# Cross-attention on eight cores: casts two units ahead, first keys in quarters, one load queue, and the last copies on two engines

## The diff under test

- In the first stage the plan is written anew. `KP` is gone; K of tile 0 is four units of a quarter each, with a bank and a copy each. The splits of c, and x, stand up to two units ahead of the products that use them: `c 1`, x and `c 2` are ahead of the first V unit in the list, `c 3` ahead of the second.
- In a split product the two chunks of high by high come first. In the first stage TensorE waits for the low halves only ahead of the matmuls that use them.
- SP issues all loads, in the order wk 0, c 0, wv 0, c 1, x, c 2, c 3, and the rest as before. ScalarE issues none.
- For the last two heads the second half of the transposed probabilities is copied by VectorE, in place of ScalarE.
- The output product waits for the low half of the PV result only ahead of its matmul with the low half.

```diff
-        plan = [("wk", 0), ("c", 0), ("KP", 0), ("wv", 0), *V(0, 0), ("c", 1), ("K", 0, 0), *V(0, 2), ("x",), ("c", 2),
-                ("KP", 1), *V(0, 4), ("c", 3), ("K", 0, 1), ("X",), ("Q", 0), ("wk", 1), *V(0, 6), ("wv", 1),
+        plan = [("wk", 0), ("c", 0), ("wv", 0), ("K", 0, 0), ("c", 1), ("x",), ("c", 2), *V(0, 0), ("K", 0, 1),
+                ("c", 3), *V(0, 2), ("K", 0, 2), ("X",), *V(0, 4), ("K", 0, 3), ("Q", 0), ("wk", 1), *V(0, 6), ("wv", 1),
...
+        def key_columns(t, i):
+            width = KW if t == 0 else BANK
+            return slice(width * i, width * i + width)
...
-            for i in range(KQ):
-                load_c(i)
+            load_wk(0)
+            load_c(0)
+            load_wv(0)
+            load_c(1)
+            sp.dma_start(x_and_nw[:], x_nw).then_inc(ld_x, 16)
+            load_c(2)
+            load_c(3)
             load_wq(0)
...
-            load_wk(act, 0)
-            load_wv(act, 0)
-            act.dma_start(x_and_nw[:], x_nw).then_inc(ld_x, 16)
...
+                    if t == NT - 1 and half == 1:
+                        continue
                     evacuate(n, probs_T[:, j, :, rows(half)], bank(n).rearrange("p (k q) -> p k q", q=DK))
...
+                elif what == "T" and i[0] >= NH - 2 and i[1] == 1:
+                    h, half = i
+                    n = number("T", h, half)
+                    dve.wait_ge(*ready(n))
+                    nc.vector.tensor_copy(probs_T[:, h % 2, :, rows(half)],
+                                          bank(n).rearrange("p (k q) -> p k q", q=DK)).then_inc(aux_free[BANKS[n]], 1)
...
-            def split_product(dst, lhs, rhs, chunks):
-                terms = [(l, r, c) for c in range(chunks) for l, r in SPLIT]
+            def split_product(dst, lhs, rhs, chunks, need):
+                terms = [(l, r, c) for l, r in ((0, 0), (1, 0), (0, 1)) for c in range(chunks)]
                 for m, (l, r, c) in enumerate(terms):
+                    if c == 0 and (l, r) in need:
+                        for wait in need[l, r]:
+                            pe.wait_ge(*wait)
...
-                    pe.wait_ge(*freed(number("PV", t)))
+                    pe.wait_ge(ctx_hi, t + 1)
...
                     for l, r in SPLIT:
+                        if l == 1:
+                            pe.wait_ge(*freed(number("PV", t)))
...
+                    if t == 0:
+                        need = {(0, 0): [(wk_hi, 1), (c_hi, h + 1)], (1, 0): [(wk_lo[0], 1)], (0, 1): [(c_lo, h + 1)]}
...
+                        if g == 0:
+                            need = {(0, 0): [(c_hi, group + 1), (wv_hi, 1)], (1, 0): [(c_lo, group + 1)],
+                                    (0, 1): [(wv_lo[0], 1)]}
```

More of the change, by code:

```diff
@@ L138, in K @@
         def K(t):
-            return [("K", t, i) for i in range(KH)]
+            return [("K", t, i) for i in range(KH)] if t < NT else []
         def scores(t):
             return [("S", t), *E(2 * t), *K(t + 1), *E(2 * t + 1)]
-        plan = [("wk", 0), ("c", 0), ("KP", 0), ("wv", 0), *V(0, 0), ("c", 1), ("K", 0, 0), *V(0, 2), ("x",), ("c", 2),
-                ("KP", 1), *V(0, 4), ("c", 3), ("K", 0, 1), ("X",), ("Q", 0), ("wk", 1), *V(0, 6), ("wv", 1),
+        plan = [("wk", 0), ("c", 0), ("wv", 0), ("K", 0, 0), ("c", 1), ("x",), ("c", 2), *V(0, 0), ("K", 0, 1),
+                ("c", 3), *V(0, 2), ("K", 0, 2), ("X",), *V(0, 4), ("K", 0, 3), ("Q", 0), ("wk", 1), *V(0, 6), ("wv", 1),
                 *scores(0), ("wk", 2), *V(1, 0, 2),
@@ L155, in cross_attention_program @@
                 *T(5), *scores(6), *V(3, 4, 6), ("PV", 5),
-                *T(6), ("S", 7), *E(14), *E(15), ("O",), ("PV", 6), *T(7), ("OM",), ("PV", 7), ("OL",)]
+                *T(6), *scores(7), ("O",), ("PV", 6), *T(7), ("OM",), ("PV", 7), ("OL",)]
         UNITS = [u for u in plan if u[0] in ("X", "Q", "K", "V", "T", "PV", "O")]
+        KEYS = [u for u in UNITS if u[0] == "K"]
         def number(*unit):
@@ L198, in _, with load_wk, load_wv @@
         def _(sp):
+            def load_wk(i):
+                a, b = WK_GROUPS[i]
+                piece = wk[P * DC * P * a:P * DC * P * b].rearrange("(p m) -> p m", p=P)
+                sp.dma_start(wk_raw[:, a:b].rearrange("p n c m -> p (n c m)"), piece).then_inc(ld_wk[i], 16)
+            def load_wv(i):
+                sp.dma_start(wv_raw[:, i].rearrange("p c m -> p (c m)"), wv[i]).then_inc(ld_wv[i], 16)
             def load_c(i):
@@ L265, in keys_hi @@
                     act.wait_ge(s_ready, 2 * (t - 2) + 2)
-                nc.scalar.copy(k_hl[:, 0, t % 2, cols], bank(n)).then_inc(k_hi, 1)
+                nc.scalar.copy(k_hl[:, 0, t % 2, cols], bank(n)[:, 0:cols.stop - cols.start]).then_inc(k_hi, 1)
             def queries_hi(g):
@@ L332, in keys_lo @@
                 n = number("K", t, h)
-                cols = slice(BANK * h, BANK * h + BANK)
-                dve.wait_ge(k_hi, KH * t + h + 1)
-                lo(k_hl[:, 1, t % 2, cols], bank(n), k_hl[:, 0, t % 2, cols]).then_inc(aux_free[BANKS[n]], 1)
+                cols = key_columns(t, h)
+                dve.wait_ge(k_hi, KEYS.index(("K", t, h)) + 1)
+                lo(k_hl[:, 1, t % 2, cols], bank(n)[:, 0:cols.stop - cols.start],
+                   k_hl[:, 0, t % 2, cols]).then_inc(aux_free[BANKS[n]], 1)
             def queries_lo(g):
@@ L419, in output @@
                 return last
[L421 to L425, removed]
             pe.wait_ge(const, 2)
@@ L449, in _ @@
                     last.then_inc(aux_ready, 1)
[L450 to L456, removed]
                 elif what == "K":
@@ L459, in _ @@
                     if t == 0:
-                        pe.wait_ge(c_lo, KQ // KH * (h + 1))
-                        keys(0, h, 1, 1).then_inc(aux_ready, 1)
-                    else:
-                        pe.wait_ge(wk_lo[group_of(WK_GROUPS, t)], 1)
-                        keys(t, h, 0, KQ // KH).then_inc(aux_ready, 1)
+                        need = {(0, 0): [(wk_hi, 1), (c_hi, h + 1)], (1, 0): [(wk_lo[0], 1)], (0, 1): [(c_lo, h + 1)]}
+                    else:
+                        need = {(0, 0): [(wk_lo[group_of(WK_GROUPS, t)], 1)]}
+                    cols = key_columns(t, h)
+                    pieces = slice(cols.start // KW, cols.stop // KW)
+                    split_product(bank(n)[:, 0:cols.stop - cols.start].rearrange("p (g k) -> p g k", k=KW),
+                                  lambda l, c: wk_hl[:, l, t, c], lambda r, c: c_hl[:, r, pieces, c], DC,
+                                  need).then_inc(aux_ready, 1)
                 elif what == "V":
                     g, first = i
-                    if first == 0:
-                        pe.wait_ge(wv_lo[g], 1)
                     for m in range(2):
                         group, k = divmod(first + m, KW // P)
+                        need = {}
                         if g == 0:
-                            pe.wait_ge(c_lo, group + 1)
+                            need = {(0, 0): [(c_hi, group + 1), (wv_hi, 1)], (1, 0): [(c_lo, group + 1)],
+                                    (0, 1): [(wv_lo[0], 1)]}
+                        elif first == 0:
+                            need = {(0, 0): [(wv_lo[g], 1)]}
                         last = split_product(bank(n)[:, VW * m:VW * m + VW], lambda l, c: c_hl[:, l, group, c, P * k:P * k + P],
-                                             lambda r, c: wv_hl[:, r, g, c], DC)
+                                             lambda r, c: wv_hl[:, r, g, c], DC, need)
                     last.then_inc(aux_ready, 1)
@@ L482, in _ @@
                     for half in range(KH):
-                        pe.wait_ge(*freed(number("K", t, half)))
+                        for unit in KEYS:
+                            if unit[1] == t and key_columns(*unit[1:]).start // BANK == half:
+                                pe.wait_ge(*freed(number(*unit)))
                         for m, (l, r) in enumerate(SPLIT):
```

14 lines of the change are left out of this document (7 added, 7 removed).

## The computation

```python
normed = hidden * rsqrt(mean(hidden ** 2, -1) + 1e-6) * norm_w    # hidden: 2 x 512 x 256
q = heads(normed @ wq)          # 16 heads of 64, wq: 256 x 1024
k = heads(keys @ wk)            # keys: 2 x 1024 x 256
v = heads(keys @ wv)
attn = softmax(q @ k.T)         # per head, 512 x 1024
out = hidden + merge(attn @ v) @ wo      # wo: 1024 x 256, all float32
```

## Baseline

| | us |
|---|---|
| three timed runs | 123.6, 123.69, 124.33 (median 123.69) |
| profiled execution | 124.41 |
| its span on the slowest core (core 6) | 122.6 |
| spans of the eight cores | 119.5 to 122.6 |
| TensorE busy on core 6 | 105.4 (86%) |
| VectorE busy | 59.2 (48%) |
| ScalarE busy | 59.2 (48%) |
| GpSimd busy | 15.0 (12%) |

### Profiler output for the unedited kernel

How to read it: one execution, slowest core, us unless ns; L and a number is a source line. 1 busy time by engine, 2 the same in 40 slices (tenths; PEclk the granted TensorE clock), 3 DMA queues, 4 the chain that set the end, 5 groups by cost and what they waited for, 6 DMA issues and landing times.

```text
span 122.6 us, 2340 instructions; the slowest of 8 cores (119.5 to 122.6 us)
## 1 busy us (share of the span) xinstructions
PE 105.4 (86%) x984; PEld 92.7 (76%) x984; DVE 59.2 (48%) x96; ACT 59.2 (48%) x111; POOL 15.0 (12%) x17
## 2 busy tenths in 40 slices
PE   5856763934999989999999999999999999999861
PEld 5745753933997977987997898799789879889660
DVE  0220223023026966956961992696299169628301
ACT  4323131031044964945927663592676458067710
POOL 2000002000024060050060031007002400000000
PEclk9995555555569999999999999999999999999998
DMA  2989994000000000000000000000000000000001
GB/s 48 261 254 325 354 332 179 0 0 0 5 0 0 0 0 5 0 0 0 8 3 0 0 5 0 0 0 5 0 0 0 5 0 0 5 0 0 0 5 43
DMA packets 2458, 5.65 MB, mean 46 GB/s; under 512 B 272, under 2 KB 784, under 8 KB 2320
## 3 DMA queue, kind: packets, MB, share of 16 engines
q1 hardware_dynamic: 2016, 4.98, 13.0%
q10 hardware_dynamic: 432, 0.53, 1.6%
HBM read 5.37 MB, written 0.13 MB: 45 GB/s over the span
## 4 chain that ended last, share of the span: by engine, by line
PE 75%; issue 16%; ACT 3%; DVE 2%; POOL 1%; POOLq 0%; DVEq 0%; ACTq 0%
PE ps L408 38%; PE ps L513 12%; PE ps L486 10%; PE ps L499 8%; PE ps L447 5%; PE ps L417 2%; ACT probs_T L283 2%; DVE c_hl L329 1%; DVE xnT L378 0%; ACT k_hl L266 0%; ACT v L283 0%; POOL rstd L233 0%; ACT c_hl L288 0%; DVE osb L399 0%; DVE xn L369 0%
## 5 line engine op out<-in xcount | busy, mean ns | idle before, releaser
L408 PE MATMUL ps<-c_hl,wk_hl 128*128 128x512 f32 (+1 forms) x108 | 27.0, 401 | 8.0 <-DVE c_hl L329 8.0
L408 PEld LDWEIGHTS ps<-c_hl,wk_hl 128*128 128x128 f32 x108 | 20.1, 210 | 14.4 <-issue 8.2
L408 PE MATMUL ps<-wv_hl,c_hl 128*128 128x256 f32 x192 | 29.4, 315 | 1.0 <-DVE wv_hl L329 1.0
L408 PEld LDWEIGHTS ps<-wv_hl,c_hl 128*128 128x128 f32 x192 | 28.5, 224 | 1.7 <-DVE wv_hl L329 1.2
L387 DVE TENSOR_REDUCE minus_max<-ps 128x1 f32<-128x1024 f32 x16 | 18.8, 1219 | 18.5 <-PE ps L486 18.5
L278 ACT ACTIVATE probs<-ps,minus_max 128x1024 f32<-128x1024 f32 x16 | 17.9, 1120 | 11.6 <-DVE minus_max L387 11.6
L283 ACT COPY probs_T<-ps 128x512 f32<-128x512 f32 x32 | 16.5, 599 | 4.1 <-PE ps L499 4.0
L513 PE MATMUL ps<-probs_T,v 128*64 128x128 f32 x256 | 16.1, 276 | 0.8 <-ACT probs_T L283 0.8
L513 PEld LDWEIGHTS ps<-probs_T,v 128*64 128x64 f32 x256 | 14.0, 137 | 2.1 <-ACT probs_T L283 0.8
L486 PE MATMUL ps<-k_hl,q_hl 64*128 64x512 f32 x96 | 13.3, 404 | 0.0
L329 DVE TENSOR_TENSOR k_hl<-ps,k_hl 128x512 fp32r<-128x512 f32 x16 | 10.3, 683 | 4.8 <-ACT k_hl L266 4.8
(11 more groups left out here) (35 smaller groups left out, 59.8 us busy)
## 6 DMA issues: line engine op xcount, KB each, us to landing
c_raw<-ctx SPq DMA_DIRECT2D x4, 256.0 KB, 5.8
wq_raw<-wq SPq DMA_DIRECT2D x2, 512.0 KB, 9.6
wo_raw<-wo SPq DMA_DIRECT2D x1, 1024.0 KB, 13.3
wv_raw<-wv SPq DMA_DIRECT2D x3, 256.0 KB, 10.1
wk_raw<-wk SPq DMA_DIRECT2D x2, 384.0 KB, 10.6
wv_raw<-wv ACTq DMA_DIRECT2D x1, 256.0 KB, 5.9
x_and_nw<-x ACTq DMA_DIRECT2D x1, 129.0 KB, 7.7
wk_raw<-wk ACTq DMA_DIRECT2D x1, 128.0 KB, 3.9
```

The costliest lines, as they stand in the source:

```text
L408: last = mm(dst, lhs(l, c), rhs(r, c), start=(m == 0), stop=(m == len(terms) - 1))
```

## Timing with the edit

The kernel now needs 14.1% less time.

The changed kernel takes 106.44 us (median of four runs, 105.95 to 108.21) against 123.77 us for the kernel before: ratio 0.8591, 95% interval 0.855 to 0.8631. A repetition gave 106.41 us, ratio 0.8473 (0.8417 to 0.853). The forecast was 107.1 us, range 104.5 to 112.5.

The account below looks back on a forecast made before the run. Bound by gaps and half clock before the first scores product, by TensorE behind it. First scores product at 20.0 + 86.3 - 1.0 = 105.3 us of span, plus 1.8 around it: 107.1 us, range 104.5 to 112.5.

Parts of the forecast that it names:

- What bounds the kernel: Before the first scores product, idle gaps from cast order and a halved clock, feeding each other; behind it, TensorE.
- Behind the first scores product: From the first scores product to the end: 86.3 us, bound by TensorE, less 1.0 us from the tail.
- The tail's two terms: Last 7 us: sharing the last copies with VectorE gains 0.8 us, the output product's later low-half wait 0.2 us.
- The layout of the first stage: Units laid out at full clock: 5.6 + 11.9 + 0.5 us of waits, first scores product at 18.0 us.
- The sign that the prediction named for itself: First scores product at 18 to 21 us on every core, V units 1.6 us, gaps under 0.5 us from 5.6 us.
- The landing of wv0: First stage: wv0, third in line on SP's queue, lands at 6.0 us; unchanged after its issue, 7.1 us.
- "Part 2: cost 0": All loads on SP's queue: cost 0, bounds -0.5 and +1.5 us.
- The clock's allowance of 2 us: First stage: 2 us added to 18.0 us for a slowest core whose clock goes up late, giving 20.0 us.
- High products first: First stage: units start before the low halves are there, worth 0.3 us at K0 and 0.3 at V0.
- B: Rival: clock stays or falls low in most of the first stage though gaps are gone; 114.1 us, chance 0.17.
- C: Rival: in the first stage casts wait for load landings instead of copies; 112 us, chance 0.08.
- D: Rival: the clock inside the loop drops because all cores are dense from the beginning; 127.4 us, chance 0.03.

Follow-up runs that it names:

- the loads alone: The kernel before with only the loads changed, all on SP's queue in the new order: 124.76 us, against 126.21 us for the kernel before.
- One transfer on the second queue: The changed kernel with c0 and x issued by ScalarE and the other loads by SP: 108.86 us, against 126.21 us for the kernel before.
- the third execution: The changed kernel with nothing altered, run a third time, on another chip: 108.89 us, against 126.88 us for the kernel before.
- tail-alone: The kernel before with only the tail changed, copies shared with VectorE and low-half wait moved: 125.14 us, against 126.88 us for the kernel before.

## Afterwards

### Why the prediction was right, and where it was off

**What bounds the kernel.** Right, and the experiments bear out both halves. Filling the gaps gives back 5.4 us through the clock alone; the order removes all of them but the one ahead of V0 and gives 14.4 us in all. The remaining 9.0 us (29.12 to 20.09) were not measured apart; the gaps come to 8.0 + 1.01 + 1.58 = 10.6 us on core 6.

**Behind the first scores product.** 86.3 - 1.0 = 85.3 us forecast, 85.34 measured on the slowest core. The tail's two terms were 0.8 and 0.2. From the start of the last transposes to the end of PV it took 118.72 - 113.79 = 4.93 us before (first row below) and 100.43 - 96.28 = 4.15 after: 0.78. From there to the end of the last output matmul 1.30 and 1.06: 0.24.

```profile
113.79 1.21 PE L499 MATMUL ps<-ident,probs 64*128 64x64 f32 x32
```

**The layout of the first stage.** The order of events was right, and so was the claim that casts lead from K1 on. The sign that the prediction named for itself was not met in full: gaps ahead of V0 of 0.64 to 1.14 us stand on five of the eight cores where none was to be over 0.5, and S0 is below its 18 us on six of them. That the time came out within 0.7 us of the forecast is partly luck, as terms cancel. TensorE's work was over-priced: I used the busy length of a V unit (1.60 us) and of Q (1.95 us), which overlap what follows. Start to start in the rows above, a V unit takes 12.31 - 10.87 = 1.44 us and K 0.72 us. From V0 to S0 it was 18.76 - 8.46 = 10.3 us, where the layout had 17.8 - 6.8 = 11.0 and 0.2 more of rounding up. Against that, V0 started at 8.46 us on the slowest core and not at 6.8, so the layout's 18.0 us became 18.76 at the full clock.

**The landing of wv0** is the term that was mis-sized: taken at 6.0 us, with 7.1 as the late end; it was 5.5 to 7.7 us over the sixteen cores of two profiles, and 7.70 on the slowest core of the first. I took the transfer rate of the slices with both queues at work (254 GB/s). In the changed kernel the slices from 2.6 to 7.8 us give 149 and 204 GB/s.

**"Part 2: cost 0"** holds for the sum, which already had wv0 at 6.0 us, but not as a statement on the queue: going back to two queues costs 1.35 us of S0, and the loads alone gain 1 us or a little more. Half a microsecond of the 1.35 or somewhat more is clock.

**The clock's allowance of 2 us** was not used by the slowest core of the first profile (its clock was full, its wv0 late) and was used in full by two cores of the second, S0 19.13 and 19.34. So the first scores product of the slowest core, forecast at 20.0 us, was at 18.76 and 19.34.

**High products first** was given 0.3 us at K0 and 0.3 at V0. Undoing it cost 0.9 us of mean S0, and 0.5 us with the halves undone too; the excess is probably V0 at the low clock on some cores, four against one in the two profiles.

**The rivals.** B (low clock through the stage) did not come: no core was slow past about 11 us in the two profiles. C (landings) came in small, as a 1.14 us gap ahead of V0 behind a ScalarE that waited 1.83 us for wv0. D (the clock inside the loop) did not come in the measured result: 1.00 in the loop of the slowest core, and the Trainium skill's 13/16 for dense matmuls on three cores of a die ("TensorE: Matmul & The Clock Gate", Part 1) is not in that trace. It is in others, below. There D came in small: some cores lose up to 3 us in the loop, and they lose more with the dense first stage than with the old one.

### What to carry to other kernels

When engines walk through one list in order, look for a cast of the next input that stands behind the copy of the current result; moving it ahead by two units cost nothing here and removed a gap per input. On TensorE price a gap twice, as idle time and as the clock that is gone for the units behind it, and test that price by filling the gaps with idle matmuls. Once the inner gaps are gone, look at the first one: which load it waits for, and what is issued beside that load. Sum TensorE's units from start to start.

### What the runs showed of the hardware

A granted clock of 1.00 in the rows is no proof of the full rate. In the repetition core 6 has a mean clock of 1.000 and yet K0 in 1.62 and V0 in 2.76 us, twice their full-rate lengths; core 5 of the kernel before is alike: its rows show 1.00 from 6.3 to 8 us, where K0 took 1.62 us. Go by the length of a known unit.

One queue moved less in the first 6 us than two: 160 GB/s from 3 to 6 us on core 2 of the changed kernel, 269 GB/s on core 6 of the kernel before. Still the load that mattered came sooner: wv's cast starts at 6.30 us on average in the repetition and at 7.46 us with the old queues beside it. What was issued beside that load is the likely reason, not a proven one ("One transfer on the second queue"). Core 2 of the first profile, with 7.70 us, is the latest of sixteen.

On one chip cores 4 to 7 ran the loop with the clock switching between 1.00 and 0.81, and so did cores 0 and 1 in the third execution's profile, once, from 17 to 32 us on core 0; their time from S0 to the end is 86.6 us where cores 2 and 3 have 85.2 and 85.3. The window view of core 5 in the third execution of the changed kernel (busy times, then clock):

```profile
10.00:20.00 10.00, 10.00 (x75) 9.24 (x74) 4.07 (x9) 4.76 (x11) 1.75 (x2) 0.86 1.00 318
20.00:30.00 10.00, 9.86 (x83) 8.55 (x82) 6.87 (x11) 6.16 (x11) 2.13 (x2) 0.81 0.05 20
30.00:40.00 10.00, 9.90 (x106) 8.37 (x104) 7.05 (x12) 6.36 (x13) 1.53 (x1) 1.00 0.00 0
40.00:50.00 10.00, 9.96 (x112) 8.78 (x110) 5.55 (x10) 6.75 (x13) 1.86 (x1) 0.91 0.01 3
```

It stretched the loop from 85.3 to 88.3 us on that core. 0.81 is the 13/16 that the Trainium skill gives in the place cited above, but the trace differs from it in that the level is not held while the load lasts: 1.00 from 30 to 40 us with TensorE busy for 9.90 of 10 us.

The reduced clock does not need the change: on that chip cores 4 to 7 of the kernel before have a mean clock of 0.89 in the run of median time, against 0.93 on cores 0 to 3, and in the tail-alone profile, with the old first stage, cores 4 and 5 take 88.1 and 87.9 us from S0 to the end. But the change brings more of it. Cores 6 and 7 take 85.3 and 85.4 us in that profile, the full-clock time, and 87.9 and 88.0 us in the changed kernel. The stretch at 0.81 that lasts from about 13 to 29 us on core 5 of the changed kernel has no counterpart on core 4 of the tail-alone profile, where the granted clock is 1.00 or 0.50 until 31 us and the first stretch at 0.81, from 39 to 44 us, lasts 5 us. These are single profiles; that dense work from the beginning is the cause is the nearest reading, and no run tests it.
